# Later exponentials in the routing, spaced weight conversions, and a last down product split by tile

## The diff under test

Three things move. The exponential of the routing weights is issued inside an expert's units (`EXP_BEHIND`: after part k of expert e) in place of ahead of them; each key is (layer, chunk, expert, part). The pieces 1, 2 and 3 of w1 are converted at the head of the experts 0, 2 and 4 where it was 0, 1 and 4. The last down product of the kernel is made tile by tile into banks 6 and 7, once all its parts are there, each tile with semaphores, an addition and a 64 KB store of its own.

```diff
-        NEXT_PIECE = (0, 1, 4)
+        NEXT_PIECE = (0, 2, 4)
...
+        EXP_BEHIND = {(1, 0, 1, 1): 0, (1, 1, 0, 1): 1, (2, 1, 2, 0): 1}
...
+            def last_down(c, e):
+
+                q = c * EXPERTS + e
+                hi, lo = mid_of(mid_hi, n, q, 0, HT), mid_of(mid_lo, n, q, 0, HT)
+                for k in range(len(PARTS[n])):
+                    wait_part(pe, n, "hi", q, k)
+                    wait_part(pe, n, "lo", q, k)
+                for t in range(CHUNKS[n][c][1]):
+                    wait_bank(pe, 6 + t)
+                    o, cols = bank[6 + t][:, P * t:P * (t + 1)], slice(P * t, P * (t + 1))
+                    for ht in range(HT):
+                        m_h, m_l = hi[:, ht, cols], lo[:, ht, cols]
+                        pe.matmul(o, m_h, w2_hi[:, e, ht, :], start=(ht == 0), stop=False, skip_group_check=True)
+                        pe.matmul(o, m_h, w2_lo[:, e, ht, :], start=False, stop=False, skip_group_check=True)
+                        ins = pe.matmul(o, m_l, w2_hi[:, e, ht, :], start=False, stop=(ht == HT - 1),
+                                        skip_group_check=True)
+                    ins.then_inc(s_last_tile[t], 1)
+
             def down(c, e):
+                if (n, c, e) == (2, 1, EXPERTS - 1):
+                    last_down(c, e)
+                    return
...
                         if (n, c, e, k) == (2, 0, 7, 0):
                             act_ffn_hidden_hi(act, n, 1)
+                        if (n, c, e, k) in EXP_BEHIND:
+                            act_route_exp(act, n, EXP_BEHIND[n, c, e, k])
                     if (n, c, e) == (1, 0, 0):
                         act_fold_bias(act)
                     if (n, c, e) == (2, 0, 5):
                         act_ffn_transposed(act, 2, 1)
-                    if (n, c, e) == (1, 0, 0):
-                        act_route_exp(act, 1, 0)
-                    if (n, c, e) in ((1, 0, EXPERTS - 1), (2, 1, 1)):
-                        act_route_exp(act, n, 1)
...
             def add(c, e):
 
                 q, (t0, tiles) = c * EXPERTS + e, CHUNKS[n][c]
+                if (n, c, e) == (2, 1, EXPERTS - 1):
+                    dve.wait_ge(f["added"], q)
+                    for t in range(tiles):
+                        dve.wait_ge(s_last_tile[t], 1)
+                        dve.scalar_tensor_tensor(out=X[:, t0 + t, :], in0=bank[6 + t][:, P * t:P * (t + 1)],
+                                                 scalar=route[:, t0 + t, e:e + 1], in1=X[:, t0 + t, :],
+                                                 op0=ALU.mult, op1=ALU.add).then_inc(s_last_added[t], 1)
+                    return
...
-            for c, (t0, tiles) in enumerate(CHUNKS[2]):
-                sp.wait_ge(F[2]["added"], EXPERTS * (c + 1))
-                sp.dma_start(out[t0:t0 + tiles].rearrange("t p d -> p t d"),
-                             X[:, t0:t0 + tiles, :]).then_inc(s_out, 16)
-            sp.wait_ge(s_out, 16 * len(CHUNKS[2]))
+            (t0, tiles), (t1, last_tiles) = CHUNKS[2]
+            sp.wait_ge(F[2]["added"], EXPERTS)
+            sp.dma_start(out[t0:t0 + tiles].rearrange("t p d -> p t d"), X[:, t0:t0 + tiles, :]).then_inc(s_out, 16)
+            for t in range(last_tiles):
+                sp.wait_ge(s_last_added[t], 1)
+                sp.dma_start(out[t1 + t:t1 + t + 1].rearrange("t p d -> p t d"), X[:, t1 + t:t1 + t + 1, :]).then_inc(s_out, 16)
+            sp.wait_ge(s_out, 16 * (1 + last_tiles))
```

More of the change, by code:

```diff
@@ L193, in build @@
         s_out = sem("stored")
+        s_last_tile = [sem(f"last_tile{t}_full") for t in range(2)]
+        s_last_added = [sem(f"last_tile{t}_added") for t in range(2)]
         s_guess, s_root = sem("root_guessed"), sem("root_ready")
```

## The program it belongs to

```python
def ffn(x):
    h = x @ W_in + b_in                                   # 128 -> 128
    logits = h @ W_gate + b_gate                          # 8 experts
    topv, topi = top_k(softmax(logits), 2)
    route = zeros.at[token, topi].set(topv / topv.sum())  # the exponential is one exp(l2 - l1)
    mid = relu(einsum('nd,edh->neh', h, W1) + b1)         # up product, all experts
    eout = einsum('neh,ehd->ned', mid, W2) + b2           # down product
    return einsum('ne,ned->nd', route, eout) @ W_out + b_out

x = x + 0.5 * ffn(layernorm(x))
x = x + attention(layernorm(x))
x = x + 0.5 * ffn(layernorm(x))
```

## The kernel as it stood

| | before |
|---|---|
| time, median of 3 runs (lowest to highest) | 277.71 us (277.36 to 278.22) |
| the profiled execution: time / span of its slowest core | 276.54 us / 274.8 us |
| TensorE matmul busy | 252.7 us (92%) |
| VectorE busy | 228.3 us (83%) |
| ScalarE busy | 200.0 us (73%) |
| GpSimd busy | 83.7 us (30%) |
| granted TensorE clock, all cores | 0.994 to 1.0 |
| loading of a 512 KB piece of w1 or w2, issue to landing | 12.7 us (median of 8) |
| storing 128 KB of the result, issue to landing | 2.0 us (median of 2) |
| chain that ended last | TensorE 50%, VectorE 26%, ScalarE 9% |

### One profiled run, no edit

How to read it: one execution, slowest core, us unless ns; L and a number is a source line. 1 busy time by engine, 2 the same in 40 slices (tenths; PEclk the granted TensorE clock), 3 DMA queues, 4 the chain that set the end, 5 groups by cost and what they waited for, 6 DMA issues and landing times.

```text
span 274.8 us, 7747 instructions; the slowest of 8 cores (272.9 to 274.8 us)
## 1 busy us (share of the span) xinstructions
PE 252.7 (92%) x3014; PEld 190.1 (69%) x3040; DVE 228.3 (83%) x676; ACT 200.0 (73%) x376; POOL 83.7 (30%) x105
## 2 busy tenths in 40 slices
PE   8899899999999999997899798969999999999994
PEld 4576677776577766763567575746777769987893
DVE  3476999998789999998967879898778658877974
ACT  2378999887999889958486446445667788976980
POOL 6153003000014006435999624333346002200000
PEclk9999999999999999999999999999999999999999
DMA  7995000000000000000000000000000000000000
GB/s 142 242 342 178 4 1 2 2 0 2 1 2 0 4 2 0 4 0 2 0 4 2 1 2 4 0 2 2 1 2 2 2 4 2 0 4 19 2 2 19
DMA packets 3219, 6.94 MB, mean 25 GB/s; under 512 B 240, under 2 KB 1904, under 8 KB 3184
## 3 DMA queue, kind: packets, MB, share of 16 engines
q1 hardware_dynamic: 3184, 6.45, 8.3%
HBM read 6.19 MB, written 0.26 MB: 23 GB/s over the span
## 4 chain that ended last, share of the span: by engine, by line
PE 50%; DVE 26%; ACT 9%; issue 6%; DMA 5%; SPq 4%; DVEq 0%; ACTq 0%
DVE mid_lo L723 7%; PE PS L1288 7%; DMA stage_km<-w 5%; PE PS L1270 5%; PE PS L506 4%; PE PS L490 4%; PE PS L508 4%; PE PS L509 4%; ACT shared L616 4%; PE PS L491 4%; PE PS L489 3%; PE PS L1273 3%; DVE X L733 3%; PE PS L1234 3%; DVE shared L1403 2%
## 5 line engine op out<-in xcount | busy, mean ns | idle before, releaser
L616 ACT ACTIVATE shared<-PS,par 128x512 f32<-128x512 f32 (+1 forms) x128 | 73.0, 599 | 7.1 <-PE PS L491 4.9
L723 DVE TENSOR_TENSOR mid_lo<-shared,mid_hi 128x512 bf16<-128x512 f32 (+1 forms) x96 | 69.6, 732 | 9.9 <-ACT mid_hi L623 4.5
L1316 ACT ACTIVATE PT<-PS 128x512 f32<-128x512 f32 x80 | 45.1, 596 | 31.5 <-PE PS L1273 18.9
L506 PE MATMUL PS<-weights,mid_hi 128*128 128x128 bf16 x384 | 66.0, 219 | 0.8 <-DVE X L733 0.8
L508 PE MATMUL PS<-weights,mid_hi 128*128 128x128 bf16 x384 | 65.9, 219 | 0.0
L509 PE MATMUL PS<-weights,mid_lo 128*128 128x128 bf16 x384 | 65.9, 219 | 0.0
L619 ACT ACTIVATE mid_hi<-PS,par 128x512 bf16<-128x512 f32 x64 | 47.1, 736 | 0.0
L490 PE MATMUL PS<-t_lo,weights 128*128 128x512 bf16 (+1 forms) x128 | 41.7, 326 | 1.1 <-issue 0.5
L491 PE MATMUL PS<-t_hi,weights 128*128 128x512 bf16 (+1 forms) x128 | 41.7, 326 | 0.0
L489 PE MATMUL PS<-t_hi,weights 128*128 128x256 bf16 (+1 forms) x115 | 36.9, 321 | 3.8 <-ACT shared L616 1.9
L506 PEld LDWEIGHTS PS<-weights,mid_hi 128*128 128x128 bf16 x384 | 37.6, 98 | 3.1 <-DVE X L733 1.0
(11 more groups left out here) (169 smaller groups left out, 464.1 us busy)
## 6 DMA issues: line engine op xcount, KB each, us to landing
stage_km<-w SPq DMA_DIRECT2D x8, 512.0 KB, 12.7
par<-p SPq DMA_DIRECT2D x1, 904.5 KB, 13.1
X<-x SPq DMA_DIRECT2D x2, 256.0 KB, 7.5
c<-k SPq DMA_DIRECT2D x1, 297.0 KB, 3.2
out<-X SPq DMA_DIRECT2D x2, 128.0 KB, 2.0
par<-p SPq DMA_DIRECT2D x1, 236.5 KB, 5.5
```

What stands on the lines that cost most here:

```text
L506: pe.matmul(o, m_h, w2_hi[:, e, ht, :], start=(ht == 0 and t == 0), stop=False, skip_group_check=True)
L616: act.activation(units_of(n, c, q, ht, ht + 1)[:, 0, :], bank[ht][:, 0:width], ACT.Relu, bias=b1[:, HT * e + ht:HT * e + ht + 1]).then_inc ...
L723: dve.tensor_tensor(lo, units, hi, ALU.subtract).then_inc(f["lo_dve"], 1)
L1316: act.activation(PT[:, i % RING, :, :], bank[4 + i % 2].rearrange("p (j q) -> p j q", j=4), ACT.Exp).then_inc(a["exp_done"], 1)
```

## On the chip

The kernel now needs 1.3% less time.

The changed kernel takes 273.88 us (273.59 to 275.25, 4 runs), the kernel before 277.8 us (277.36 to 278.22, 4 runs); the ratio is 0.9872, 95% interval 0.985 to 0.9895. The profiled execution took 273.66 us and its slowest core spans 271.8 us.

A forecast was written before the change was run, and what follows sets the result against it. TensorE, busy 92% of the span, was taken to bound the feed-forwards, waiting for ScalarE to empty up banks. Terms 1.3 + 0.6 + 1.7 + 0.7 = 4.3 us, counted as 3.6, gave 274.1 us, range 272.4 to 276.2.

The forecast's parts named there:

- Second layer: Second layer's exponential: ScalarE's 2.29 us idle goes, TensorE's up product runs through and ends about 1.7 us earlier.
- End of the first chunk: Exponential at the first chunk's end: ScalarE idles 1.36 us, TensorE loses less behind it; 0.6 us counted.
- Tail: Last down product in banks 6 and 7 waits only for its low half, additions overlap the second tile: 0.7 us.
- Start: Expert 1's units go ahead of first exponential and second w1 piece; TensorE's next up product runs through: 1.3 us less.
- The route to a slower kernel: Both chunks: VectorE waits for the later exponential, down products wait more than up products gain: 279 us; slower, chance 0.04.

## Review

### Why the prediction was right in its sum, and where its steps missed

The forecast was 274.1 us, faster; measured were 273.88 us. The main cause of the gain is the one the forecast gave: ScalarE stood in program order behind two of the routing's exponentials, while TensorE needed it to empty its banks, and with the exponentials behind units of the next expert it empties them first. With the second layer's exponential put back alone the kernel took 275.64 us and its last chunk 22.96 us in place of 21.29. With that of the first layer's second chunk put back alone it took 274.84 us, with 1.40 us more in the stretches of the trace. The two are 3.1 of the 3.9 us by which the time fell. The tail gives 0.9, the start nothing.

Step by step:

- **Second layer, forecast 1.7 us.** Measured 1.67. The reading was that an up product which stops twice (0.50 and 0.74 us in the trace) would run through, and that the exponential's input comes during expert 2's first part, so that VectorE loses nothing. Both are so: ScalarE had waited 2.29 us for that input and now issues the exponential straight behind the high half, without a wait, and VectorE does not wait for the result.
- **End of the first chunk, forecast 0.6 us.** The exponential of the first layer's second chunk had made ScalarE wait 1.36 us. Right mechanism, size off: 1.40. TensorE's nearest gain was 0.62 us, as forecast. Not counted was a wait of TensorE for VectorE further on (0.60 us for the low half of the attention input), which disappears too; there the gain grows from 0.62 to 1.38.
- **Tail, forecast 0.7 us.** Measured 0.91: 0.60 to the issue of the last store, a little under the forecast, and 0.31 that it did not count, as the last store is 64 KB and ends sooner than one of 128 KB (issue to landing 1.6 and 2.0 us in the profiles). TensorE's last product had waited 0.84 us for an addition to free bank 5. In a bank of its own it waits only for its low half, the last addition starts 0.34 us earlier, and it is one in place of two. With the old tail put back the same two stretches took 0.59 and 0.31 us more.
- **Start, forecast 1.3 us.** The forecast let TensorE's next up product run through and counted its waits as gained. This step failed: in time it is worth nothing, and in the schedule it costs. With the first exponential and the second w1 conversion put back, the kernel took 273.98 us, and its first chunk was not longer but 0.64 us shorter (49.73 us against 50.37). The forecast followed TensorE only to its next product, where 0.41 to 1.49 us are saved (it was read from the core whose w1 piece landed last, which has the most), and called ScalarE's waits the limit. VectorE was the limit of that stretch: it makes every low half, ScalarE may refill a unit only when VectorE has read it, and it stands in order behind the same exponential. In the changed kernel it idles 2.12 us for the exponential, which comes behind two units with their high halves (1.14 us each), and starts its first additions 13.2 us behind the first unit where it had been 12.04 to 13.11. The moved conversion also lets GpSimd's subtraction run beside two of its low halves, which take 2.25 us in place of 1.29. Some 15 us later TensorE waits 0.65 and 0.28 us for low halves, and ScalarE 1.76 us. With the exponential one unit earlier VectorE waited 0.98 us and TensorE not at all, and the first chunk was 1.25 us shorter on the cores whose clock held. With the conversion alone put back, the exponential came 0.95 us later and VectorE lost 0.96 less beside GpSimd, and the chunk stayed at 50.39.
- **The route to a slower kernel** that the forecast named (VectorE held by the exponential, low halves late) was therefore real, in the first chunk alone: it took back that stretch's gain and 0.64 us more, and the kernel stayed far from the 279 us that the forecast gave it. In the second chunk VectorE waited 0.35 us.

The forecast's terms sum to 4.3 us, of which it counted 3.6, for waits for low halves that come back. The measured terms sum to 3.3 (1.67 + 1.40 + 0.91 - 0.64). Waits of that kind did come back, at the start alone, and its term fell short by 1.9 us; the other terms made up for 1.0 of it. The time fell by 3.9 us by the medians and by 3.6 by the ratio, whose interval is 2.9 to 4.2. So the closeness of 274.1 to 273.88 is in part luck: a step that failed, two that were too small and a discount offset each other. The number was better than its steps.

For the low halves beside GpSimd, the Trainium skill ("SBUF — State Buffer", section "Who interferes with whom") states that a VectorE instruction with two SBUF inputs contends with a GpSimd instruction that reads SBUF. The trace agrees: VectorE's subtraction reads the units and the high half from SBUF, and a pair took 2.25 us beside GpSimd and 1.29 us where GpSimd had ended or not begun.

### What to carry to other kernels

When one engine's small operation sits in the middle of another's chain, moving it later helps the engine that issues it and delays the one that waits. Count both, and follow the second engine to where its product is next needed, not just to the next wait that disappears. Here the same move was worth 1.67, 1.40 and nothing. What went with it was how long the issuing engine had waited for the input (2.29, 1.36 and 0.51 us) and so how long the input then lay ready: VectorE waited 0, 0.35 and 2.12 us for the result. Check also what a moved operation releases on a third engine, and what that will run beside. At a kernel's end, a free bank for the last product and a small last store gave 0.9 us together here.

### What the runs showed of the hardware

- With the first exponential one unit earlier, the granted clock of TensorE fell to 0.81 on cores 4 to 7, between its two levels of 1.2 and 2.4 GHz: from about 24 to 38 us, on one die, while TensorE was busy nearly without a break (3.70 to 3.95 of 4 us in the window in which it fell), and its first chunk took about 2.5 us more there. Then it was 1.00 again, with TensorE as busy (3.95 to 4.00 of 4 us). Cores 0 to 3 kept 1.00 in that stretch with the same program. So a gain of 1.25 us in the schedule did not appear in the time of the slowest core.
- Three more of the eight profiled executions show 0.81 at that place, all on the second die: on cores 6 and 7 for as long with the old tail, and on cores 4 to 7 for some 6 us with the second chunk's exponential or the w1 conversion alone put back. Where the schedule was the changed kernel's, VectorE set the pace there and a slower TensorE cost less: with the old tail the first chunk took 51.49 and 51.61 us on the two cores, 1.1 and 1.2 more than 50.37, and the short falls cost at most 0.17. Whether a start in which TensorE stops less makes the fall more frequent was not tried.
- The Trainium skill ("TensorE: Matmul & The Clock Gate", section "Seeing it yourself") tells of a peak-current limiter that takes a whole die to 13/16 of its clock, 0.81. The traces agree in the value, and in three of the four executions in that a whole die is hit; with the old tail core 5 kept 1.00 beside cores 6 and 7.
- On 24 of the 64 profiled cores, in every kernel, the clock also fell for a short time between 180 and 192 us, in the attention (core 3 of the kernel before: TensorE busy 2.10 of 4 us at a mean of 0.90, then 4.00 at a mean of 0.67). The second chunk and attention took 153.2 us on such a core of the changed kernel where it is 152.3 on the others. This too moves the slowest core by 0.9 us.
- Where the clock holds and no load is waited for, ScalarE's stretches repeat from core to core to within 0.04 us (the changed first chunk: 50.36 to 50.40 on 8 cores), while the times of whole runs scatter by over 1 us. What scatters is the arrival of the first loads (first unit from 16.86 to 21.15 us over these runs) and the clock. Single changes of half a microsecond are to be read from stretches.
- Before the change a conversion on ScalarE waited for the landing of its w1 piece, and the first expert's stretch took 6.64 to 7.71 us by core; with the conversion one expert later it is 5.24 to 5.26 on all of them. The steadiness brought no time, as VectorE set the pace.
